# Turned embeddings with four samples side by side, and all group copies on ScalarE

### Which function is being tuned?

```python
e = jnp.stack([tbl_0[ids[:, 0]], tbl_1[ids[:, 1]], ..., tbl_26[ids[:, 26]]], axis=1)   # 512 x 27 x 128
dot = jnp.einsum('bnd,bmd->bnm', e, e)
z = dot.reshape(512, 27 * 27)[:, idx]        # idx: the 351 pairs i < j
h = jnp.concatenate([z, dense_ctx], axis=1)  # 367 columns
h = jnp.maximum(h @ W_top1 + b_top1, 0.0)    # 512
h = jnp.maximum(h @ W_top2 + b_top2, 0.0)    # 256
y = h @ W_top3
```

### Which lines change?

`rows_t` held, for each chunk, 128 samples of 32 features each (27 used), features side by side. Now it holds 16 blocks of eight samples; in a block, two halves (the first and the second sample of each product), in each 32 features, and for each feature four samples side by side. A whole copy therefore writes runs of four elements (16 bytes) in place of single elements 128 bytes apart. A group copy writes runs of four samples for up to four features, which are 64 bytes together, in place of four features of a sample. The product reads its weights and its moving columns with features 16 bytes apart and its two samples 512 bytes apart. The ids are put in another order on the host, so that each result lands where it did. No group is copied by VectorE any more.

```diff
     KSIZE = [PAIRS + hi - lo for lo, hi in DENSE]
     TURNS = NF + STEPS_ROUND
     PAIR = 2
+    RUN = 4
     assert FIRSTS * KT == NF and max(KSIZE) <= P
     DVE_QUADS, ACT_QUADS = (2, 3), (0, 1)
     HALF = T1 // 2
...
         ids_sb = sb("ids_sb", [P, CHUNKS * NG], I32)
         ident = sb("ident", [P, P])
         rows = sb("rows", [P, ROWBUFS, NG, P])
-        rows_t = sb("rows_t", [P, CHUNKS, P, QUAD])
+        rows_t = sb("rows_t", [P, CHUNKS, P // (PAIR * RUN), PAIR, QUAD, RUN])
         ids_wide = sb("ids_wide", [TP, TABLEBUFS, B], I32)
         row_no = sb("row_no", [TP, BLOCKS])
         minus_row_no = sb("minus_row_no", [TP, BLOCKS])
...
 
         def dve_turns(n):
 
-            return turns[n][0] == "group" and turns[n][1] % 2 == 1 and n < LAST_WHOLE
+            return False
 
         def act_turns(n):
             return turns[n][0] != "tiles" and not dve_turns(n)
...
         def copy_group(copy, n):
 
             c, first, end = GROUPS[n]
-            return copy(rows_t[:, c, :, first:end],
-                        turn_banks[bank_at[turn_at["group", n]]][:, 0:end - first, :].rearrange("d f b -> d b f"))
+            return copy(rows_t[:, c, :, :, first:end, :].rearrange("d u s f j -> d (u s) f j"),
+                        turn_banks[bank_at[turn_at["group", n]]][:, 0:end - first, :].rearrange("d f (u j) -> d u f j", j=RUN))
 
         block = ctx.enter_context(nc.Block())
 
...
                 for k in range(FILLG):
                     m = FILLG * f + k
                     for g in range(SQ // PAIR):
-                        first = SQ * m + PAIR * g
-                        two = rows_t[:, c, first:first + PAIR, :]
+                        u, j = divmod(SQ // PAIR * m + g, RUN)
+                        two = rows_t[:, c, u, :, :, j]
                         rows_used = QUAD + NF
                         last = nc.tensor.matmul(prod_ps[PAIR * QUAD * g:PAIR * QUAD * g + rows_used, m, 0:PAIR * NF],
                                                 two.rearrange("d s i -> d (s i)")[:, 0:rows_used], two[:, :, 0:NF],
...
                 nc.vector.scalar_tensor_tensor(z_sb[:, 1, :], z_sb[:, 0, :], 0.0, w3_sb[:], ALU.max, ALU.mult,
                                                accum_out=y_sb[:, c:c + 1]).then_inc(y_made, 1)
 
-            nc.vector.memset(rows_t[:].rearrange("d c (b s) i -> d (c b) s i", s=PAIR)[:, :, 0, NF:QUAD], 0.0).then_inc(margins_zero, 1)
+            nc.vector.memset(rows_t[:, :, :, 0, NF:QUAD, :].rearrange("d c u i j -> d (c u) (i j)"), 0.0).then_inc(margins_zero, 1)
             dve.wait_ge(row_no_ready, 1)
             nc.vector.tensor_copy(row_ps, row_no[:]).then_inc(rows_placed, 1)
             dve.wait_ge(rows_placed, 1)
...
                     onehots(k + AHEAD)
                 if h == 1:
                     act.wait_ge(product_done, 2 * (k + 1))
-                    nc.scalar.copy(rows_t[:, :, :, k].rearrange("d c b -> d (c b)"),
+                    nc.scalar.copy(rows_t[:, :, :, :, k, :].rearrange("d c u s j -> d (c u s) j"),
                                    turn_banks[bank_at[turn_at["whole", k]]][:].rearrange("d a b -> d (a b)")[:, 0:B]
+                                   .rearrange("d (u j) -> d u j", j=RUN)
                                    ).then_inc(act_turned, 1)
 
             def group(n):
...
 
 
 
-    ids = a["ids"][:, order].reshape(B // P, P // QUAD, QUAD, NF).transpose(0, 2, 1, 3).reshape(B // P, P, NF)
+    ids = a["ids"][:, order].reshape(B // P, 2, 2, 16, 2, NF).transpose(0, 3, 2, 4, 1, 5).reshape(B // P, P, NF)
     n_dense = a["dense_ctx"].shape[1]
     rounds, firsts, dense = ring_places(NF, n_dense)
     n_rows = a["W_top1"].shape[0]
```

### What does the profiler show before the change?

How to read it: one execution, slowest core, us unless ns; L and a number is a source line. 1 busy time by engine, 2 the same in 40 slices (tenths; PEclk the granted TensorE clock), 3 DMA queues, 4 the chain that set the end, 5 groups by cost and what they waited for, 6 DMA issues and landing times.

```text
span 111.3 us, 2280 instructions
## 1 busy us (share of the span) xinstructions
PE 94.9 (85%) x933; PEld 79.7 (72%) x933; DVE 79.7 (72%) x83; ACT 68.5 (61%) x94; POOL 63.1 (57%) x67
## 2 busy tenths in 40 slices
PE   4977999869998999969996979598997969985980
PEld 4963868558876778748774778588996958975960
DVE  4099999999999999999999003949506933195512
ACT  5099899999999999999953040363701373027020
POOL 3777787867877778777777777777760000000000
PEclk9999999999999999999999999999999999999999
DMA  1899988878587685899222112221110000000000
GB/s 46 244 323 394 374 292 283 144 280 240 155 278 148 253 228 189 259 376 295 64 65 53 53 47 59 66 55 47 53 47 24 6 0 0 6 0 0 0 0 1
DMA packets 6930, 15.15 MB, mean 136 GB/s; under 512 B 1716, under 2 KB 2488, under 8 KB 6920
## 3 DMA queue, kind: packets, MB, share of 16 engines
q1 hardware_dynamic: 5000, 11.08, 31.1%
q0 software_dynamic: 1920, 3.94, 13.0%
HBM read 15.01 MB, written 0.00 MB: 135 GB/s over the span
## 4 chain that ended last, share of the span: by engine, by line
DVE 43%; PE 30%; issue 9%; DMA 9%; SPq 3%; ACT 3%; DVEq 0%
DVE onehot L477 22%; PE prod_ps L358 13%; DVE table_lo L469 10%; DMA table_sb<-in_tbl 9%; DVE table_sb L429 5%; PE mlp_ps_dve L395 5%; PE prod_ps L328 4%; PE turned_ps L383 2%; DVE rows_t L254 2%; SPq L268 2%; PE turned_ps L395 2%; PE mlp_ps_dve L383 1%; SPq L270 1%; PE mlp_ps_act L383 1%; PE turned_ps L370 1%
## 5 line engine op out<-in xcount | busy, mean ns | idle before, releaser
L301 POOL DMA_INDIRECT rows<-in_tbl,ids_sb x60 | 62.3, 1039 | 19.1 <-issue 17.4
L477 DVE TENSOR_TENSOR onehot<-ids_wide,mlp_ps_dve 128x1536 fp32r<-128x1536 int32 x24 | 40.9, 1745 | 3.2 <-DMA ids_wide<-in_ids_whole 3.2
L328 PE MATMUL prod_ps<-onehot,table_hi 128*128 128x512 f32 x64 | 18.0, 402 | 1.7 <-DVE onehot L477 1.6
L539 ACT ACTIVATE distance<-ids_wide,minus_row_no 128x512 f32<-128x512 int32 x24 | 16.0, 719 | 3.4 <-DMA ids_wide<-in_ids_whole 3.3
L328 PE MATMUL prod_ps<-onehot,table_lo 128*128 128x512 f32 x64 | 17.4, 393 | 0.1
L429 DVE STREAM_TRANSPOSE table_sb<-prod_ps 128x864 f32<-128x864 f32 x8 | 8.2, 1062 | 12.6 <-PE prod_ps L358 12.6
L411 ACT COPY packed<-table_sb 32x351 f32<-32x351 f32 x8 | 6.4, 804 | 16.9 <-DVE table_sb L433 10.7
L358 PE MATMUL prod_ps<-rows_t 128*59 128x54 f32 x512 | 14.7, 218 | 2.3 <-DVE table_sb L429 1.4
L358 PEld LDWEIGHTS prod_ps<-rows_t 128*59 128x59 f32 x512 | 14.2, 134 | 3.1 <-issue 1.8
L328 PEld LDWEIGHTS prod_ps<-onehot,table_hi 128*128 128x128 f32 x64 | 11.4, 188 | 4.9 <-issue 2.9
L469 DVE TENSOR_TENSOR table_lo<-table_sb,table_hi 128x1024 fp32r<-128x1024 f32 x12 | 14.5, 1216 | 0.0
(11 more groups left out here) (45 smaller groups left out, 92.3 us busy)
## 6 DMA issues: line engine op xcount, KB each, us to landing
table_sb<-in_tbl SPq DMA_DIRECT2D x12, 512.0 KB, 5.6
ids_wide<-in_ids_whole SPq DMA_DIRECT2D x12, 256.0 KB, 4.7
rows<-in_tbl,ids_sb POOLq DMA_INDIRECT x60, 4.1
w_sb<-in_w SPq DMA_DIRECT2D x1, 768.0 KB
w_sb<-in_w SPq DMA_DIRECT2D x1, 512.0 KB
w_sb<-in_w SPq DMA_DIRECT2D x1, 128.0 KB
b_sb<-in_b SPq DMA_DIRECT2D x1, 128.0 KB
packed_t<-in_dense SPq DMA_DIRECT2D x2, 10.0 KB
```

The source lines that it names most:

```text
L301: nc.gpsimd.indirect_dma_start(out=rows[:, c % ROWBUFS, slot - WHOLE, :], out_offset=None, in_=tables[slot][:, :], in_offset=bass.Indirect ...
L328: last = nc.tensor.matmul(ps[:].rearrange("d a b -> d (a b)")[:, 0:B], part[:, k % PARTBUFS, b * P:(b + 1) * P], onehot[:, k % PARTBUFS, b ...
L477: nc.vector.tensor_tensor(onehot[:, k % PARTBUFS, blocks[0]:blocks[-1] + 1, :], ids_wide[:, k % TABLEBUFS, :].unsqueeze(1).to_broadcast(sh ...
L539: nc.scalar.activation(distance[:, i, :], ids_wide[:, k % TABLEBUFS, :], ACT.Abs, bias=minus_row_no[:, b:b + 1]).then_inc(distance_made, 1)
```

### What were the times without the change?

| what | value |
|---|---|
| median of 3 runs | 113.05 us (113.04 to 113.11) |
| profiled execution, its own time | 113.14 us |
| its span in the trace | 111.3 us |
| PE busy (TensorE matmul) | 94.9 us, 85% |
| DVE busy (VectorE) | 79.7 us, 72% |
| ACT busy (ScalarE) | 68.5 us, 61% |
| POOL busy (GpSimd) | 63.1 us, 57% |
| chain that ended last | DVE 43%, PE 30%, issue 9%, DMA 9% |
| granted TensorE clock | 1.00 |

### What did the forecast say?

Until the first product VectorE was taken to set the pace, with ScalarE and TensorE nearly full. With free spaced reads, 113.05 - 2.2 (VectorE's relief) - 0.4 (last whole copy) = 110.4 us, range 109.4 to 123.0 us.

### Faster or slower?

Slower: a run takes 12.7% more time than it did.

The kernel became slower: 127.53 us (median of 4 runs, 126.77 to 128.22) against 113.05 us, ratio 1.1265 with a 95% interval of 1.1236 to 1.1294. An execution more than 1.5% above the fastest of the same kernel counts as slow, and all ratios are of the others. The profiled execution took 126.77 us, with a span of 125.0 us; before, the span was 111.3 us. So 13.7 us of span are to be found.

A forecast was written before the change was run, and what follows sets the result against it.

The forecast's parts named there:

- the upper end: Top of the predicted range, 109.4 to 123.0 us, which was to hold both free and slowed reads by TensorE.
- The copies of whole tables get faster: ScalarE's twelve whole copies: runs of 16 bytes cut 1.11 to 0.65 us each, gaining about 5.5 us.
- ScalarE can take VectorE's four group copies: Before the first product: ScalarE gives back about 2.6 us for these copies, out of about 5.5 us gained.
- VectorE is relieved of 2.46 us: Four group copies leave VectorE, the pace-setter before the first product: 0.547 + 0.682 + 0.547 + 0.680 us.
- 2.2 us reach the first product: Part of VectorE's 2.46 us taken as gained, since TensorE may hold back a little.
- the last copy ahead of it gives 0.4 us more: Last whole copy, alone on the path just before the first product: 1.03 us falls to 0.65 us.
- TensorE's small idle time: Before the first product: TensorE was 0.68 and 1.00 us short of full in two stretches, limiting the gain.
- 2.6 us that were expected: Earlier start of the first product: 2.2 us from VectorE's relief and 0.4 us from the last whole copy.
- Reads 16 bytes apart cost TensorE nothing: In the four products of embeddings: spaced reads are free, giving 110.4 us; held a little likelier than the other side.
- The strongest way to the other side: Each product takes 6.3 us, four add 10.5 us, ending near 120.9 us; chance of slower 0.43.
- The factor of 1.71: Slowdown assumed for TensorE's spaced reads, from ScalarE's whole copy against its group copy, 1111/650.

### Why was the prediction wrong?

The main cause of the slowdown is the product of the embeddings, whose two operands TensorE now reads with features 16 bytes apart. A chunk's 128 passes took 7.3 us in place of 3.7 us, four times on the path: 14.6 us more, of which the copies gave back 0.95 us, which makes the 13.7 us by which the span grew. With both operands side by side again, and all else of the change kept, they took 3.7 us, and the kernel 110.99 to 113.72 us.

The prediction was that such a read costs nothing, with 110.4 us as the likeliest time and 123.0 us as the upper end. Point by point:

- *The copies of whole tables get faster, from 1.11 to 0.65 us, and ScalarE can take VectorE's four group copies.* Right: 0.57 us, and ScalarE's busy time fell from 68.5 to 64.9 us with the four copies in it.
- *VectorE is relieved of 2.46 us, of which 2.2 us reach the first product; the last copy ahead of it gives 0.4 us more.* The 0.4 us came (1.03 to 0.59 us). Of the 2.2 us only about 0.5 us did: the last one-hot product ahead of the first product of embeddings ended at 63.19 us, not 63.71 us. The sum took TensorE's small idle time as the next bound and left out the gathers. TensorE came sooner to the eighth group of gathered rows and stood 2.91 us for it (0.90 us before); it was turned at 51.25 us, even later than the 50.10 us of before. Two things met there. GpSimd issued the group's last gather at 45.00 us, not at 42.67 us: of the 29 gathers ahead of it 8 took over 1.4 us to issue where the others took 0.94 to 1.10 us (5 before), and each of these long ones in both traces began while VectorE formed a table's remainder; that the one causes the other was not tested. And the loads of the layers' weights ran beside it: when they were held back until that group was turned, in the kernel with two samples side by side, which also leaves all group copies to ScalarE, the wait was gone, but TensorE then stood 5.34 us for the next gather, which ran beside those loads. Whether a later place for them would keep the gain was not tried. The lost relief is not steady either: with the weights alone read side by side, and all else ahead of the first product as in the change, that wait was 1.27 us and the first product started 2.09 us sooner than before the change, of the 2.6 us that were expected.
- *Reads 16 bytes apart cost TensorE nothing, since the passes share the array and their operands may be fetched ahead of use.* This is the step that failed. No row supported it. With the weights alone spaced a chunk took 7.18 us, with the moving columns alone 6.51 us, with both 7.34 us: some 0.95 ns for a column of either read, the longer of the two nearly setting the time. When both lay side by side a pass took 28.7 ns, which is 0.49 ns for each of its 59 columns of weights. There was little room to hide it: before the change, TensorE's load of weights was already recorded busy for 3.64 us of the first product's 3.70 us, as this row shows (us, then PE, PEld, DVE, ACT, POOL, granted clock, DMA share, GB/s):

```profile
64.80:68.50 3.70, 3.70 (x129) 3.64 (x130) 0.00 (x0) 0.38 (x1) 2.79 (x4) 1.00 0.21 54
```

That this row should have warned is an argument; the doubled product is what the runs show.
- *The strongest way to the other side is that TensorE pays what ScalarE pays for writes 128 bytes apart, 1.71 times, which ends near 120.9 us.* Right in place and direction, but sized too small: the factor was 7.33/3.67 = 2.0, which is 4.1 us more for four products; with the 1.65 us that the first stage fell short of, 120.9 + 4.1 + 1.65 = 126.7 us, and the traced execution took 126.77 us. The upper end of 123.0 us left 2.1 us for a worse factor and a smaller relief, and the two took 5.75 us. The factor of 1.71 also came from two unlike copies: the group copy under it read PSUM 512 bytes apart. After the change the same whole copies took 0.57 us in place of 1.11 us, a factor of 1.96, close to TensorE's 2.0. That the two engines slow down for one reason was not tested.

The Trainium skill, in "Advanced Engine Details and Errata", section "SBUF Cachelines", states lines of 16 bytes of which an access pattern needs at least two hits to go at full speed. The runs agree: two features in 16 bytes took 3.82 to 3.88 us for a chunk, little over the 3.68 us of features side by side, and one feature in 16 bytes 7.3 us. The Trainium skill, in "SBUF — State Buffer", section "Door 1: The DMA port swizzle", draws from the same lines that four fp32 can be strided over for free; here that stride doubled the product, and the measurement decides.

### What carries over to other kernels?

A layout between two engines has a price on both sides: before a copy's writes are made cheaper by spreading what a matmul reads, find how full the loads of weights and the moving reads are in the rows, since a stretch that they fill already leaves little room to hide a slower read. Here features 8 bytes apart served both sides (0.61 us for a copy, 3.88 us for a product), though the whole kernel was no faster than before (ratio 1.0114); features 16 bytes apart served only the copies. And when an engine that sets the pace is relieved, follow the next wait in the trace, a gather here, before the relief is put into the sum.

### What did the runs show of the hardware?

- TensorE reads a column that lies 16 bytes from the next in about 0.95 ns, for weights and moving columns alike, and the two reads overlap: 7.18 and 6.51 us alone, 7.34 us together. At 8 bytes a chunk took 3.82 to 3.88 us, against 3.68 us side by side.
- Where these reads set the pace, the half clock cost nothing: the second product ran at a granted clock of 0.50 for some 3 us of its 7.30 us and was no slower than the others. One-hot products, which read their operands side by side, did pay: 16 of them took 6.02 us at the half clock and 3.65 us at the full one.
- A wait of about 3 us for one gather could cost more than itself: in the trace with both operands side by side the granted clock fell to half right behind it, and 16 one-hot products took 5.01 us in place of 3.65 us. It did not always fall: after waits of 2.91 and 3.07 us at the same place, in the traces of the change and of two samples side by side, the clock stayed at 1.00.
- ScalarE's copy of 512 numbers from PSUM took 1.11 us when it wrote single elements 128 bytes apart, 0.61 us in runs of 8 bytes and 0.57 us in runs of 16 bytes.
